# Two heads' scores in one product, new score and routing order, GpSimd work between its indirect sends

**Profiler page.** How to read it: one execution, slowest core, us unless ns; L and a number is a source line. 1 busy time by engine, 2 the same in 40 slices (tenths; PEclk the granted TensorE clock), 3 DMA queues, 4 the chain that set the end, 5 groups by cost and what they waited for, 6 DMA issues and landing times.

```text
span 789.8 us, 23781 instructions
## 1 busy us (share of the span) xinstructions
PE 713.3 (90%) x7089; PEld 584.4 (74%) x7089; DVE 496.7 (63%) x1435; ACT 422.4 (53%) x960; POOL 420.3 (53%) x654
## 2 busy tenths in 40 slices
PE   0679999998999999999999769999999999999991
PEld 0346666676667766677666469999999999999991
DVE  3355667766677767767777445656655555568863
ACT  1226677666677767667775535454444344443440
POOL 5401223765566666666646536756666544444541
PEclk9978999999999999999999889999999999999996
DMA  2444545555565556555553122222222232157724
GB/s 56 136 119 132 150 125 145 161 166 136 171 173 175 162 139 178 148 170 140 158 152 79 50 58 55 83 68 73 72 72 69 78 89 66 48 173 233 215 72 160
DMA packets 103795, 96.85 MB, mean 123 GB/s; under 512 B 16174, under 2 KB 93362, under 8 KB 103608
## 3 DMA queue, kind: packets, MB, share of 16 engines
q1 hardware_dynamic: 86584, 74.26, 34.6%
q0 software_dynamic: 8640, 16.87, 6.3%
q10 hardware_dynamic: 8448, 4.20, 1.8%
HBM read 55.46 MB, written 40.72 MB: 122 GB/s over the span
## 4 chain that ended last, share of the span: by engine, by line
PE 69%; DMA 11%; SPq 8%; issue 5%; DVE 4%; ACT 2%; POOL 1%; POOLq 0%; DVEq 0%; ACTq 0%
PE u_b L1346 12%; PE score_b L1151 7%; PE u_b L1191 6%; PE m_a L1336 5%; PE turned_b L1173 4%; PE score_b L1109 4%; DMA head_rows<-qk 3%; SPq L252 3%; PE score_b L205 3%; PE score_b L207 3%; PE turned_b L207 3%; PE turned_b L206 3%; PE m_a L1135 3%; PE turned_b L205 3%; PE score_b L206 3%
## 5 line engine op out<-in xcount | busy, mean ns | idle before, releaser
L508 POOL DMA_INDIRECT expert_results<-v,qs x142 | 143.0, 1007 | 130.9 <-ACT v L1055 103.0
L577 DVE TENSOR_REDUCE nm<-score_b 128x8 f32<-128x960 f32 x128 | 148.1, 1157 | 92.6 <-PE score_b L1151 90.9
L477 POOL DMA_INDIRECT expert_rows<-rows,places x128 | 127.7, 998 | 69.2 <-POOL rows L467 45.3
L970 ACT ACTIVATE pT<-turned_b 120x1024 f32<-120x1024 f32 x128 | 130.9, 1023 | 59.7 <-PE turned_b L1173 46.2
L813 DVE TENSOR_TENSOR v<-turned_b,v 128x352 f32<-128x352 f32 x142 | 74.4, 524 | 109.4 <-ACT v L1050 107.9
L1050 ACT ACTIVATE v<-score_b 128x352 f32<-128x352 f32 x142 | 65.9, 464 | 141.5 <-PE turned_b L207 141.4
L1346 PE MATMUL u_b<-w_s,v 128*128 (+1 forms) x852 | 121.0, 278 | 2.7 <-DVE v L819 1.8
L1346 PEld LDWEIGHTS u_b<-w_s,v 128*128 128x128 f32 (+1 forms) x852 | 106.0, 191 | 10.5 <-issue 6.7
L1151 PEld LDWEIGHTS score_b<-ks,qs 63*128 63x128 f32 x1024 | 68.2, 190 | 36.4 <-issue 36.4
L1191 PE MATMUL u_b<-pT,v 120*32 120x128 f32 x2048 | 86.3, 289 | 0.3 <-ACT pT L970 0.2
L1151 PE MATMUL score_b<-ks,qs 63*128 63x120 f32 x1024 | 86.2, 288 | 0.0
(11 more groups left out here) (142 smaller groups left out, 1402.5 us busy)
## 6 DMA issues: line engine op xcount, KB each, us to landing
head_rows<-qk SPq DMA_DIRECT2D x32, 496.0 KB
qs<-head_rows SPq DMA_DIRECT2D x192, 64.0 KB
ks<-head_rows SPq DMA_DIRECT2D x96, 120.0 KB
qs<-expert_rows SPq DMA_DIRECT2D x142, 64.5 KB, 2.1
qs<-expert_results SPq DMA_DIRECT2D x16, 512.0 KB, 4.3
x_s<-in_x SPq DMA_DIRECT2D x32, 128.0 KB
out<-x ACTq DMA_DIRECT2D x16, 256.0 KB, 3.1
c_s<-in_ctx_in SPq DMA_DIRECT2D x32, 120.0 KB
```

Source lines behind the costliest of these rows:

```text
L477: eng.indirect_dma_start(xs_dram[n >= EARLY], bass.IndirectOffsetOnAxis(ap=places[:, n % 2, u, k:k + 1], axis=0), rows[:, h, k, :], None). ...
L508: eng.indirect_dma_start(y_dram[i], bass.IndirectOffsetOnAxis(ap=where, axis=0), y_s[:, q, :], None, bounds_check=2 * T_OF[i] - 1, oob_is_ ...
L577: eng.tensor_reduce(nm[:, p % 2, :].rearrange("p (a h n u) -> p a h n u", a=2, h=2, u=2)[:, :, h, :, u], score_b[:, :, 0:4 * K].rearrange( ...
L970: eng.activation(pT[0:K, g % 2 * 1024:g % 2 * 1024 + 1024].rearrange("k (a t) -> k a t", a=2), turned_b[0:K, :, :], ACT.Exp).then_inc(c.ex ...
```

**Old kernel.**

| what | value |
|---|---|
| time, median of 3 (lowest to highest) | 795.62 us (793.73 to 798.76) |
| time of the profiled execution | 791.51 us |
| its span | 789.8 us |
| TensorE (PE) busy over the span | 713.3 us, 90% |
| VectorE (DVE) / ScalarE (ACT) / GpSimd (POOL) busy | 496.7 / 422.4 / 420.3 us |
| share of the last chain: PE / DMA / SyncE's queue (SPq) / DVE / ACT | 69 / 11 / 8 / 4 / 2% |
| first and last product of `scores` (L1151) start | 40.5 and 433.4 us |
| products of `scores`, of `turned_scores` (L1173) and of `mix` (L1191) | 1024, 512 and 2048 |
| maxima (L577): number, mean of one | 128, 1157 ns |
| stacking transfers of a pair, number and size each | 6 of 64.0 KB, 3 of 120.0 KB |
| DMA share and rate, 200 to 320 us | 0.59, 165 GB/s |

**Computes.**

```python
h = layernorm(x)
q, k, v = h @ wq.T + bq, ctx @ wk.T + bk, ctx @ wv.T + bv      # 16 heads of 8 columns
p = softmax(q @ k.T / sqrt(8))                                 # per sequence and head: 128 x 120
x = x + (p @ v) @ wo.T + bo
t = layernorm(x).reshape(-1, 128)                              # 8192 tokens
s = softmax(t @ gate_w.T)                                      # 8 experts
top2 = top_k(s + expert_bias, 2)                               # a token goes to two experts
for each pair (token, e): r = t * s[e];  out[token] += (silu(r @ w1[e]) * (r @ w3[e])) @ w2[e]   # hidden 352
x = x + out
```

**Patch.**

- A product of `scores` takes the queries of one head and the keys of two heads side by side, with zeros where a key row belongs to the other head (`qd`, `k2`): four products of 240 columns for a half in place of eight of 120. The turned scores keep the old form with stacks of their own (`kd`, `q2`). Each pair is thus stacked twice, in 9 + 9 transfers in place of 9, into two buffers each in place of three.
- The columns of the projections, and the layout in DRAM, are permuted so that a transfer reads one run of 4 KB per partition, not four runs of 1 KB. The write to DRAM becomes four runs of 1 KB per partition, and the copy in DRAM has three buffers.
- The bias is loaded as a row and turned by TensorE.
- The ranks take the sum of the two choices (`all_picked`, a new VectorE step): five products in place of ten.
- The order of steps of all engines is new; `scores` runs eight to nine halves ahead of `turned_scores`.
- GpSimd multiplies and places the rows one by one, between one indirect send and the next, with four buffers; in the expert part, 20 of the last 24 sends go one in every fourth round of the tiles, with small memsets around them.

```diff
-    qk_dram = nc.dram_tensor("head_rows", [2, P, 4 * P + 4 * K], F32, kind="Internal").ap()
+    qk_dram = nc.dram_tensor("head_rows", [3, 4, P, 2 * P], F32, kind="Internal").ap()
...
-        qk = sb("qk", [P, 2, 4 * P + 4 * K], F32R)
-        QH, QL, KH, KL = slice(0, 2 * P), slice(2 * P, 4 * P), slice(4 * P, 4 * P + 2 * K), slice(4 * P + 2 * K, 4 * P + 4 * K)
-        qs, ks = sb("qs", [P, 3, 4, 2, 2, P], F32R), sb("ks", [P, 3, 4, 2 * K], F32R)
+        W = 2 * P
+        qk = sb("qk", [P, 2, 4 * W], F32R)
+        QH, QL, KH, KL = slice(0, W), slice(W, 2 * W), slice(2 * W, 2 * W + 2 * K), slice(3 * W, 3 * W + 2 * K)
+        qd, k2 = sb("qd", [P, 2, 4, 2, P], F32R), sb("k2", [P, 2, 2, 4, W], F32R)
...
-        chosen = sb("chosen", [P, 2, 5, 2, E], BF16)
+        chosen, picked = sb("chosen", [P, 2, 4, 2, E], BF16), sb("picked", [P, 2, 5, E], BF16)
...
+        rows = sb("rows", [P, 4, 2, ROW])
+        second_row, spacer = sb("second_row", [P, E]), sb("spacer", [P, 32])
...
@@ -206,6 +218,10 @@
             eng.matmul(out, lh, rl, start=False, stop=False, **where)
             return eng.matmul(out, ll, rh, start=False, stop=True, **where)
...
@@ -228,40 +244,51 @@
             def write_rows(p):
                 eng.wait_ge(c.ql, p + 1)
                 eng.wait_ge(c.kl, p + 1)
-                if due(p - 1):
-                    eng.wait_ge(stacked_q, STACK_Q * (p - 1))
-                    eng.wait_ge(stacked_k, STACK_K * (p - 1))
-                eng.dma_start(qk_dram[p % 2], qk[:, p % 2, :].bitcast(F32)).then_inc(qk_out, 16)
-            def stack_q(p):
-                eng.wait_ge(qk_out, 16 * (p + 1))
-                if due(4 * p - 8): eng.wait_ge(c.ST, 4 * p - 8)
-                eng.wait_ge(cleared_q, min(p + 1, 3))
-                parts = qk_dram[p % 2].rearrange("(s x e) c -> e x s c", x=16, e=2)
-                for t, cols in enumerate((QH, QL, QH)):
+                eng.wait_ge(consts, N_CONSTS)
+                if p >= 3:
+                    eng.wait_ge(scores_in[(p - 3) % 2], STACK * nth(p - 3))
+                    eng.wait_ge(turned_in[(p - 3) % 2], STACK * nth(p - 3))
+                eng.dma_start(qk_dram[p % 3].rearrange("t p c -> p t c"),
+                              qk[:, p % 2, :].rearrange("p (t c) -> p t c", t=4).bitcast(F32)).then_inc(qk_out[p % 2], 16)
+            def stack_scores(p):
+                eng.wait_ge(qk_out[p % 2], 16 * nth(p))
+                if due(4 * p - 4): eng.wait_ge(c.S, 4 * p - 4)
+                eng.wait_ge(cleared_q, 2 * min(p + 1, 2))
+                for t, part in enumerate((0, 1, 0)):
+                    eng.dma_start(qd[t:P:4, p % 2, :, :, :].rearrange("p s b q -> p (s b q)").bitcast(F32),
+                                  qk_dram[p % 3, part].rearrange("(x s) c -> x (s c)", s=4)).then_inc(scores_in[p % 2], 16)
+                for t, part in enumerate((2, 2, 3)):
                     for e in range(2):
-                        eng.dma_start(qs[4 * e + t:P:8, p % 3, :, e, :, :].rearrange("p s b q -> p s (b q)").bitcast(F32),
-                                      parts[e, :, :, cols]).then_inc(stacked_q, 16)
-            def stack_k(p):
-                eng.wait_ge(qk_out, 16 * (p + 1))
-                eng.wait_ge(consts, N_CONSTS)
-                if due(4 * p - 8): eng.wait_ge(c.ST, 4 * p - 8)
-                parts = qk_dram[p % 2].rearrange("(s x) c -> x s c", x=32)
-                for t, cols in enumerate((KH, KH, KL)):
-                    eng.dma_start(ks[t:P:4, p % 3, :, :].bitcast(F32), parts[:, :, cols]).then_inc(stacked_k, 16)
+                        eng.dma_start(k2[4 * e + t:P:8, p % 2, e, :, :].rearrange("p s c -> p (s c)").bitcast(F32),
+                                      qk_dram[p % 3, part].rearrange("(x e s) c -> e x (s c)", e=2, s=4)[e]
+                                      ).then_inc(scores_in[p % 2], 16)
+            def stack_turned(p):
+                eng.wait_ge(qk_out[p % 2], 16 * nth(p))
+                if due(4 * p - 4): eng.wait_ge(c.ST, 4 * p - 4)
+                eng.wait_ge(cleared_q, 2 * min(p + 1, 2))
+                for t, part in enumerate((2, 2, 3)):
+                    eng.dma_start(kd[t:P:4, p % 2, :, :].rearrange("p s c -> p (s c)").bitcast(F32),
+                                  qk_dram[p % 3, part].rearrange("(x s) c -> x (s c)", s=4)).then_inc(turned_in[p % 2], 16)
+                for t, part in enumerate((0, 1, 0)):
+                    for e in range(2):
+                        eng.dma_start(q2[4 * e + t:P:8, p % 2, e, :, :, :].rearrange("p s b q -> p (s b q)").bitcast(F32),
+                                      qk_dram[p % 3, part].rearrange("(x e s) c -> e x (s c)", e=2, s=4)[e]
+                                      ).then_inc(turned_in[p % 2], 16)
             def write_maxima(p):
                 eng.wait_ge(c.nm_e, p + 1)
-                if due(p - 1): eng.wait_ge(nm_in, 16 * (p - 1))
+                if due(p - 1): eng.wait_ge(nm_in[p % 2], 16 * nth(p - 2))
                 eng.dma_start(nm_dram[p % 2].rearrange("(h q) -> h q", q=P), nm_s[:, p % 2, :].bitcast(F32)
-                              ).then_inc(nm_out, 16)
+                              ).then_inc(nm_out[p % 2], 16)
             def stack_maxima(p):
-                eng.wait_ge(nm_out, 16 * (p + 1))
-                if due(4 * p - 8): eng.wait_ge(c.ST, 4 * p - 8)
-                eng.dma_start(qs[63:P:64, p % 3, :, :, :, :].rearrange("p s e b q -> p (s e b q)").bitcast(F32),
-                              nm_dram[p % 2].rearrange("(a n) -> a n", a=2)).then_inc(nm_in, 16)
+                eng.wait_ge(nm_out[p % 2], 16 * nth(p))
+                if due(4 * p - 4): eng.wait_ge(c.ST, 4 * p - 4)
+                eng.wait_ge(cleared_q, 2 * min(p + 1, 2))
+                eng.dma_start(q2[63:P:64, p % 2, :, :, :, :].rearrange("p e s b q -> p e (s b q)").bitcast(F32),
+                              nm_dram[p % 2].rearrange("(e a n) -> a e n", e=2, a=2)).then_inc(nm_in[p % 2], 16)
             def load_piece(n):
...
             for n in range(-6, QUADS + 6):
-                at(write_rows, 2 * n + 6, PAIRS)
-                at(load_c, 2 * n + 9, PAIRS, 1)
-                at(load_x, 2 * n + 10, PAIRS, 1)
-                at(write_maxima, 2 * n + 4, PAIRS)
-                at(stack_k, 2 * n + 6, PAIRS)
-                at(stack_maxima, 2 * n + 4, PAIRS)
-                at(stack_q, 2 * n + 6, PAIRS)
-                at(load_x, 2 * n + 11, PAIRS, 1)
-                at(write_rows, 2 * n + 7, PAIRS)
-                at(load_c, 2 * n + 10, PAIRS, 1)
-                at(write_maxima, 2 * n + 5, PAIRS)
-                at(stack_k, 2 * n + 7, PAIRS)
-                at(stack_maxima, 2 * n + 5, PAIRS)
-                at(stack_q, 2 * n + 7, PAIRS)
-                at(load_piece, n + 3, QUADS)
+                at(write_maxima, 2 * n - 3, PAIRS)
+                at(stack_scores, 2 * n - 1, PAIRS)
+                at(stack_maxima, 2 * n - 3, PAIRS)
+                at(load_c, 2 * n + 1, PAIRS, 1)
+                at(write_rows, 2 * n, PAIRS)
+                at(load_piece, n - 2, QUADS)
+                at(load_x, 2 * n + 4, PAIRS, 1)
+                at(stack_turned, 2 * n - 2, PAIRS)
+                at(write_maxima, 2 * n - 2, PAIRS)
+                at(stack_scores, 2 * n, PAIRS)
+                at(stack_maxima, 2 * n - 2, PAIRS)
+                at(write_rows, 2 * n + 1, PAIRS)
+                at(load_c, 2 * n + 2, PAIRS, 1)
+                at(stack_turned, 2 * n - 1, PAIRS)
+                at(load_x, 2 * n + 5, PAIRS, 1)
                 later(n)
...
+            const(eng.memset(qd[:, :, :, :, :].bitcast(F32), 0.0))
+            const(eng.memset(qk[:, :, :].rearrange("p b (t c) -> p b t c", t=4)[:, :, 2:4, 2 * K:W].bitcast(F32), 0.0))
...
-            def gated_rows(b):
-                n, u, h = b // 4, b % 4, b % 2
-                eng.wait_ge(c.gates, n + 1)
-                eng.wait_ge(c.xn2, b + 1)
-                if due(b - h): eng.wait_ge(scat[h], 16 * (b - h))
-                settled(eng)
-                eng.tensor_tensor(rows[:, h, :, 0:D], xn2[:, n % 2, u:u + 1, :].broadcast_to((P, 2, D)),
-                                  gates[:, n % 2, u, :].unsqueeze(2).broadcast_to((P, 2, D)), ALU.mult).then_inc(c.rows, 1)
-                eng.tensor_copy(rows[:, h, :, D:ROW].bitcast(I32),
-                                place_of[:, b:b + 1, :].rearrange("p a k -> p k a")).then_inc(c.placed, 1)
+            def gated_row(b, k):
+                n, u = b // 4, b % 4
+                if k == 0:
+                    eng.wait_ge(c.gates, n + 1)
+                    eng.wait_ge(c.xn2, b + 1)
+                    if due(n): eng.wait_ge(scat[u], 32 * n)
+                    settled(eng)
+                eng.tensor_tensor(rows[:, u, k, 0:D], xn2[:, n % 2, u, :],
+                                  gates[:, n % 2, u, k:k + 1].broadcast_to((P, D)), ALU.mult).then_inc(c.rows, 1)
+            def placed_row(b, k):
```

(237 more changed lines are left out.)

257 lines of the change are left out of this document (97 added, 160 removed).

**Predicted.** TensorE was taken to bound the attention part: 40 us off for scores and 3 for ranks, a few added for the longer lead, gave some 755 us; 12 given back for SyncE's queue made 767 us, range 745 to 798.

**Outcome.** New time over old: 1.130, so slower.

| what | before | after |
|---|---|---|
| time, median (lowest to highest), 10 runs each | 796.14 us (793.34 to 805.38) | 899.78 us (897.34 to 903.34) |
| ratio to before, 95% interval | | 1.130 (1.126 to 1.133) |
| span of the profiled execution | 789.8 us | 895.9 us |
| first product of `scores` starts | 40.5 us | 43.8 us |
| last product of `turned_scores` starts | 449.8 us | 550.7 us |

The kernel is 13% slower. Of the 106.1 us of span, 97.6 lie between the first `scores` and the last `turned_scores` product (409.3 us before, 506.9 after), 3.3 before it and 5.2 behind it. A pair takes 506.9/32 = 15.8 us in place of 12.8.

A forecast was written before the change was run, and what follows sets the result against it.

The forecast's parts named there:

- TensorE bounds the attention part before the change: Attention part before the change: TensorE sets the pace, busy 115.34 of 120 us from 200 to 320 us.
- 43 us gained: TensorE's path: 40 us from the score products over 128 halves, and 3 us from the ranks.
- 12 given back: SyncE's queue: it mostly follows, with some waits of TensorE for stacks now two deep, costing 12 us.
- a few for the longer lead: Beginning of the kernel: the longer lead of the scores should cost a few microseconds.
- I expect something between, say 0.45 us each, 8 us, so that the queue mostly follows: SyncE's eighteen stacking transfers per pair: 8 us, between 6.5 us at 0.36 us each and 12.3 us at the old cost.
- a transfer that issues in 0.36 us: SyncE's queue: with contiguous 4 KB runs, a stacking issue may come near the one-run-per-partition write's 0.36 us, 6.5 us for eighteen.
- a pair would last 11: Attention part: a pair lasts about 12.3 us before and would last 11 us after the change.
- plus about 3 for the rest: SyncE's queue, slower case only: about 3 us per pair for other transfers, beside 12.3 us for stacks.
- The strongest way to a slower end: SyncE's issues stay at 0.6 to 0.7 us: 15 us per pair, about 875 us; slower by over 1% had chance 0.15.
- 0.31 us per half: Score products on TensorE: eight took 0.59 us, four should take 0.28 us; over 128 halves 40 us.

**Why the prediction was wrong.**

**The cause.** The change doubles the stacking transfers from nine to eighteen per pair of sequences, and all are issued by SyncE, where each costs about 0.6 us. SyncE then needs 15.5 us per pair, more than TensorE's 12.8, and the attention part runs at SyncE's pace: 506.9 us in place of 409.3, which is 97.6 of the 106 us lost. Shown by runs on the chip: with the same bytes in twelve transfers in place of eighteen (two heads written over each other, so the scores are wrong) the kernel took 792.1 us in place of 899.8; with eighteen transfers of half the bytes it took 901.5 us; with the whole change and only three of the eighteen issued by ScalarE it took 857.1 us. In these three and in the changed kernel SyncE got through 178 to 183 issues in 120 us, 0.66 to 0.67 us each with the gaps, and never more. The kernel before, with nine more transfers of 16 KB per pair and the waits for them, took 954.3 us; part of that is its old order, in which the queue also stands and waits for a write to land.

**Where TensorE's pace was read: right.** The prediction said that TensorE bounds the attention part before the change, busy 115.3 of 120 us. With the queue relieved, the new kernel did gain: 767.2 us with twelve stacking transfers of which SyncE issued nine, 2.9% (1.5 to 4.3%) under before. That the new product is what brought it was worked out from the chain of waits; no run has it alone. That this is also the time forecast for the change is chance: there it came of 43 us gained, 12 given back and a few for the longer lead.

**The step that failed: "I expect something between, say 0.45 us each, 8 us, so that the queue mostly follows".** The forecast named the queue and worked out 12.3 us per pair for eighteen issues at the old cost, then took off a third because the runs became contiguous, by the example of a transfer that issues in 0.36 us. That example is a write of all 128 partitions from SBUF; the stacking transfers go to 16 or 32 partitions that lie four or eight apart, and nothing had shown that the length of the runs was what set their cost. It was not: the median issue was 595 ns with four runs of 1 KB per partition before, 589 ns with one run of 4 KB after, 590 ns with one of 2 KB and 589 ns with one of 1 KB. Eighteen took 11.2 us, not 8. The queries' transfers before the change (min/median/max in ns):

```profile
L243 SPq DMA_DIRECT2D qs<-head_rows x192: 563/595/1734, 29.1 to 421.3; - x192
```

The Trainium skill ("Perfetto Trace Analysis", section What "DMA-bound" means) also advises larger descriptors for a queue bound in this way; in these runs that brought nothing, and fewer transfers or a second issuing engine did.

**The rest of the queue was left out of the sum.** Against the 8 us stood "a pair would last 11", but the queue also carries the rows' write, the maxima's write and read, the inputs and the weights: 15.5 - 11.2 = 4.3 us per pair. Even at 0.45 us each the total would have been 12.3 us, already more than TensorE's 11 to 12. The prediction had these figures ("plus about 3 for the rest") only in its other case.

**The price of being wrong was nearly right.** The strongest way to a slower end was put as 15 us per pair and 875 us. It came so, at 15.5 to 15.8 us per pair and 899.8 us. The pairs took 3.0 us longer each where it had put 2 to 3, 97.6 us in all and not 80, and 8.5 us more came before and behind them. The chance given to it was only 0.15. TensorE's clock fell as well: the engine, made to wait up to 4.4 us at a pair's start, got the lower clock behind the pause, 0.82 of full speed over 200 to 320 us in place of 0.97, so that four products took 0.71 to 0.80 us in place of 0.42. With SyncE's queue full that did not set the pace, but it hides what the product saves.

**The gain was mis-sized too.** "0.31 us per half", 40 us in all, came from four turned products that took 0.28 us in the chain. That row was the low end: in the same chain four turned products took 0.28 to 0.49 us. The four new ones took 0.42 us at full clock where the eight old ones took 0.59, so 0.17 us per half and 22 us in all. Predicted for the relieved kernel from this, 771 us; measured 767.2.

**The new order and the GpSimd work: small.** With the new order and steps but a single stack and the old products the kernel took 814.7 us, 1.7% (0.4 to 3.0%) above before, so 3 to 24 us go with them; the relieved kernel, 4 us under a sum that gives the order no cost, leaves little room for that. The two don't quite agree, and which is right stays open. From the last turned product to the end the changed kernel takes 345 us and the one before 340. How much of that the late sends of GpSimd have was not tried.

**What to carry to other kernels.**

Count what a queue issues per round, all of it, and compare that sum with the round of the busiest engine before adding transfers: this queue was issuing 87 of every 120 us while the DMA engines' share stood at 0.6, and a good half more issues did not fit. Price a new transfer by one with the same partition pattern, not by the fastest in the trace. When the queue is full, merge transfers or give some to another engine's queue; making them smaller or more contiguous need not help.

**What the runs showed of the hardware.**

- The issue of a transfer of DRAM rows into 16 or 32 partitions set apart from each other took 587 to 607 ns (median), at 16, 32, 64, 120 and 128 KB and at runs of about 1, 2 and 4 KB. Two kinds over 128 adjacent partitions were cheaper, at very different sizes: 338 ns for a tile of 64.5 KB, 382 ns for the write of 512 KB; the load of the inputs (128 partitions, two runs each) took 0.53 us or more (median of a kernel). Whether the spaced partitions are the reason was not isolated.
- The DMA engines moved 244 GB/s in the relieved kernel and 172 in the changed one, from the same transfers' bytes per pair. Their share and rate followed the pace of the kernel and said nothing on the cause.
- A transfer into 32 partitions with one run of 4 KB each made 48 packets: the 96 that moved to ScalarE's queue raised its count from 8,448 to 13,056. Writing six pairs of transfers per pair of sequences as six single ones took 3,072 packets off, 16 for each transfer saved. So each transfer added 16 packets of its own, and a run of 4 KB was one packet.
- ScalarE issued the same transfers at 617 ns each (median), so a second queue adds capacity at much the same price.
